# One more fed step per unit, and the low part of a scan's input made on TensorE instead of GpSimd

## What was changed

The number of fed steps of an inner unit goes from two (3 and 7) to three (3, 7 and 11); the very first unit goes from none to one (11), and the last keeps its four. Their spreads are issued earlier, four slots ahead, and GpSimd's products for them always two slots ahead, where that of step 7 was three slots ahead before. GpSimd's subtraction for the low part goes, save for the first unit. In its place ScalarE writes the rounded high part into the stack itself, TensorE computes `uu` minus that part in PSUM by an identity and a negated identity, and ScalarE copies the rest into the stack. The four DMAs per unit that filled the stack go, save for the first unit; of `uu` only the 32 rows that fed steps read are stored. C's products and copies come one slot later. The final part has two calls in another order.

```diff
-FED, FED_LAST = (3, 7), (3, 7, 11, 15)
+FED, FED_LAST = (3, 7, 11), (3, 7, 11, 15)
...
-K_XI, K_DT, K_DP, K_OUT, K_Z, K_MS, K_B, K_C = range(8)
+K_XI, K_DT, K_DP, K_OUT, K_Z, K_MS, K_B, K_LO, K_C = range(9)
...
+        minus = sb("minus", [D, 3 * D], F32R)
...
-                if not (isinstance(w, int) and w == 1):
-                    eng.wait_ge(uu_stored, 16 * (w - 1))
+                eng.wait_ge(uu_stored, 32 * w)
...
-            if s == 10:
-                eng.wait_ge(hi_made, w + 1)
-                if not (isinstance(unit[0], int) and w == 0):
-                    eng.wait_ge(stack_moved, 64 * w)
-                ops.tensor_tensor(lo[:, :], uu, hi[:, :].bitcast(F32), ALU.subtract).then_inc(lo_made, 1)
+        def first_low(eng, ops):
+            eng.wait_ge(hi_made, 1)
+            ops.tensor_tensor(lo[:, :], uu, hi[:, :].bitcast(F32), ALU.subtract).then_inc(lo_made, 1)
...
-                for f in (3, 4):
-                    if cur is not None and s + f in fed_steps(cur) and f == (3 if s + f == FED[0] else 4):
-                        n, g = step_no(cur, s + f), group_of(s + f)
-                        sp.wait_ge(hc_summed, n + 1 - H_RING)
-                        sp.dma_start(hst[(s + f) % H_RING],
-                                     uu_hbm[cur[1], g * GR:(g + 1) * GR, :].unsqueeze(0).to_broadcast([NS, GR, T])) \
-                            .then_inc(uu_spread[fed_turn(cur, s + f)[0]], 16)
...
+                into, f = (cur, s + 4) if s + 4 < STEPS else (nxt, s + 4 - STEPS)
+                if into is not None and f in fed_steps(into):
+                    n, g = step_no(into, f), group_of(f)
+                    sp.wait_ge(hc_summed, n + 1 - H_RING)
+                    sp.dma_start(hst[f % H_RING],
+                                 uu_hbm[into[1], g * GR:(g + 1) * GR, :].unsqueeze(0).to_broadcast([NS, GR, T])) \
+                        .then_inc(uu_spread[fed_turn(into, f)[0]], 16)
...
-                if s == 9:
+                if s == 11:
...
-                if s == 10:
-                    move(hi, hi_made, stack_moved, unit, 0)
-                if s == 12:
-                    move(lo, lo_made, stack_moved, unit, 1)
...
-                sp.wait_ge(u_made, unit_no(unit) + 1)
-                sp.dma_start(uu_hbm[unit[1]], uu).then_inc(uu_stored, 16)
-            def move(src, made, moved, unit, k):
...
-                sp.wait_ge(made, w + 1)
+                sp.wait_ge(u_made, w + 1)
+                sp.dma_start(uu_hbm[b, FED_ROWS:P - 2 * GR], uu[FED_ROWS:P - 2 * GR, :]).then_inc(uu_stored, 16)
+                sp.wait_ge(dl_stored, 16 * w + 16)
+                sp.dma_start(uu_hbm[b, P - 2 * GR:P], uu[P - 2 * GR:P, :]).then_inc(uu_stored, 16)
+            def move(src, made, k):
+                sp.wait_ge(made, 1)
...
-                    if (k, side) == (0, 1):
-                        sp.wait_ge(dl_stored, 16 * w + 16)
-                    if (k, side) == (1, 1) and not (isinstance(w, int) and w == 0):
-                        sp.wait_ge(uu_stored, 16 * w)
-                    sp.dma_start(stack[b][k * D:(k + 1) * D, side * T:(side + 1) * T].bitcast(F32),
-                                 src[side * D:(side + 1) * D, :].bitcast(F32)).then_inc(moved, 16)
+                    sp.dma_start(stack[0][k * D:(k + 1) * D, side * T:(side + 1) * T].bitcast(F32),
+                                 src[side * D:(side + 1) * D, :].bitcast(F32)).then_inc(stack_moved, 16)
...
-                    move(hi, hi_made, stack_moved, (0, 0), 0)
+                    move(hi, hi_made, 0)
...
-                    move(lo, lo_made, stack_moved, (0, 0), 1)
+                    move(lo, lo_made, 1)
+                if k == 2:
+                    store_inputs((0, 0))
...
-            pool_share(pool, nc.gpsimd, (0, 0), 10)
+            first_low(pool, nc.gpsimd)
...
-                for f in (2, 3):
-                    if cur is not None and s + f in fed_steps(cur) and f == (2 if s + f == FED[0] else 3):
-                        k, turn = fed_turn(cur, s + f)
-                        pool.wait_ge(uu_spread[k], 16 * turn)
-                        nc.gpsimd.tensor_tensor(hst[(s + f) % H_RING], hst[(s + f) % H_RING], brep[cur[1]], ALU.mult) \
-                            .then_inc(fed, 1)
+                if cur is not None and s + 2 in fed_steps(cur):
+                    k, turn = fed_turn(cur, s + 2)
+                    pool.wait_ge(uu_spread[k], 16 * turn)
+                    nc.gpsimd.tensor_tensor(hst[(s + 2) % H_RING], hst[(s + 2) % H_RING], brep[cur[1]], ALU.mult) \
+                        .then_inc(fed, 1)
...
+                    for part_, sign in enumerate((0.0, -1.0, 0.0)):
+                        nc.scalar.activation(minus[:, part_ * D:(part_ + 1) * D], cst[0:D, IDN:IDN + D], ACT.Copy,
+                                             scale=sign)
...
-                if s == 9:
+                if s == 10:
...
-                    act.wait_ge(stack_moved, 64 * w)
-                    act.wait_ge(lo_made, w)
-                    nc.scalar.copy(hi[:, :], uu).then_inc(hi_made, 1)
+                    for side in range(2):
+                        made = nc.scalar.copy(stack[b][0:D, side * T:(side + 1) * T], uu[side * D:(side + 1) * D, :])
+                    made.then_inc(hi_made, 1)
...
-                for kind, dst, half, at in ((K_B, brep[b], 0, 12), (K_B, brep[b], 1, 12), (K_C, crep[b], 0, 13),
-                                            (K_C, crep[b], 1, 14)):
+                if s == 13:
+                    for half, src in enumerate(prep_bank):
+                        act.wait_ge(prep_mm, prep_no(unit, K_LO, half))
+                        for side in range(2):
+                            at = side * T + half * H
+                            kept = nc.scalar.copy(stack[b][D:2 * D, at:at + H], src[side * D:(side + 1) * D, :])
+                        kept.then_inc(prep_read, 1)
+                for kind, dst, half, at in ((K_B, brep[b], 0, 12), (K_B, brep[b], 1, 12), (K_C, crep[b], 0, 14),
+                                            (K_C, crep[b], 1, 15)):
...
-                if s in (12, 13):
-                    half = s - 12
+                if s == 12:
+                    pe.wait_ge(hi_made, w + 1)
+                    for half, dst in enumerate(prep_bank):
+                        n = prep_no(unit, K_LO, half)
+                        pe.wait_ge(prep_read, n - 2)
+                        nc.tensor.matmul(dst[:, :], ident, uu[:, half * H:(half + 1) * H], start=True, stop=False)
+                        for side in range(2):
+                            at = side * T + half * H
+                            last = nc.tensor.matmul(dst[:, :], minus[:, D - side * D:3 * D - side * D],
+                                                    stack[b][0:D, at:at + H], start=False, stop=(side == 1))
+                        last.then_inc(prep_mm, 1)
+                if s in (13, 14):
+                    half = s - 13
...
+                if s == 13:
+                    pe.wait_ge(uu_stored, 32 * w + 32)
...
-                    if t == (DIRECT if begins else 0):
-                        if begins:
-                            pe.wait_ge(sel_done, 1)
-                        pe.wait_ge(stack_moved, 64 * unit_no(unit) + 64)
+                    if begins and t == DIRECT:
+                        pe.wait_ge(sel_done, 1)
+                        pe.wait_ge(stack_moved, 64)
+                    if t == 0:
+                        pe.wait_ge(prep_read, prep_no(unit, K_LO, 1))
```

More of the change, by code:

```diff
@@ L67 @@
             14: (15, 16)}
-PER_BLOCK = 25
+PER_BLOCK = 29
 ARENA = 33000
@@ L109, in fed_steps @@
     if isinstance(unit[0], int) and unit == (0, 0):
-        return ()
+        return FED[2:]
     return FED_LAST if isinstance(unit[0], int) and unit == (BLOCKS - 1, 1) else FED
 def fed_no(unit, s):
-    return 4 * unit[0] + (2 * unit[1] - 1 + fed_steps(unit).index(s))
+    return 6 * unit[0] + (3 * unit[1] - 1 + FED_LAST.index(s))
 def fed_turn(unit, s):
-    k = fed_steps(unit).index(s)
-    return k % 2, 2 * unit[0] + (unit[1] + k // 2)
+    k = FED_LAST.index(s)
+    if k % 2 == 0:
+        return 0, 4 * unit[0] + (2 * unit[1] + k // 2)
+    return 1, 2 * unit[0] + (unit[1] + k // 2)
 def driven_no(unit, s):
@@ L129, in driven_no @@
         return done
-    return 2 * (STEPS - 2) * unit[0] + ((STEPS - 2) * unit[1] + 2 + done)
+    return 2 * (STEPS - 3) * unit[0] + ((STEPS - 3) * unit[1] + 2 + done)
 def first_no(i, b):
-    return PER_BLOCK * i + (2 if b else -11)
+    return PER_BLOCK * i + (2 if b else -13)
 def prep_no(unit, kind, k=0):
@@ L149, in prep_no @@
     if kind == K_MS:
-        return first_no(i, b) - 5
+        return first_no(i, b) - 7
     if kind == K_OUT:
         return first_no(i + 1, b) + 5 - b
-    at = {K_XI: k, K_DT: 2, K_DP: 3 - b + k, K_Z: 6 - b + k, K_B: 9 - b + k, K_C: 11 - b + k}[kind]
+    at = {K_XI: k, K_DT: 2, K_DP: 3 - b + k, K_Z: 6 - b + k, K_B: 9 - b + k,
```

(13 more changed lines are left out.)

## What the kernel has to compute

```python
def mamba_block(x, inproj, convw, convb, xproj, dtw, dtb, Alog, Dp, outw):
    xi, z = jnp.split(x @ inproj.T, 2, axis=-1)          # DI = 128 channels
    ...                                                  # causal convolution over 4 taps
    xi = jax.nn.silu((xc + convb[None, :, None]).transpose(0, 2, 1))
    dbc = xi @ xproj.T
    delta = jax.nn.softplus(dbc[..., :DTR] @ dtw.T + dtb)
    Bm = dbc[..., DTR:DTR + N]                           # N = 16 states per channel
    Cm = dbc[..., DTR + N:]
    A = -jnp.exp(Alog)
    dA = jnp.exp(delta[..., None] * A)
    bx = (delta * xi)[..., None] * Bm[:, :, None, :]
    def step(h, t):
        da, b_, c = t
        h = da * h + b_
        return (h, jnp.einsum('bdn,bn->bd', h, c))
    ...
    return (y + Dp * xi) * jax.nn.silu(z) @ outw.T
```

## Where the time went without the edit

| | |
|---|---|
| time, median of 3 runs | 610.69 us (610.68 to 611.54) |
| the profiled execution: time, span | 612.03 us, 610.2 us |
| VectorE (DVE) busy | 539.0 us (88%) |
| GpSimd (POOL) busy | 484.3 us (79%) |
| TensorE (PE) busy | 448.4 us (73%) |
| ScalarE (ACT) busy | 328.4 us (54%) |
| from 300 to 355 us: DVE, POOL, PE, ACT busy | 52.71, 51.01, 40.08, 32.60 of 55.00 us |
| DMA share, granted TensorE clock, 300 to 355 us | 0.93, 0.84 |

### One profiled run, no edit

How to read it: one execution, slowest core, us unless ns; L and a number is a source line. 1 busy time by engine, 2 the same in 40 slices (tenths; PEclk the granted TensorE clock), 3 DMA queues, 4 the chain that set the end, 5 groups by cost and what they waited for, 6 DMA issues and landing times.

```text
span 610.2 us, 6316 instructions
## 1 busy us (share of the span) xinstructions
PE 448.4 (73%) x1786; PEld 173.1 (28%) x1786; DVE 539.0 (88%) x524; ACT 328.4 (54%) x454; POOL 484.3 (79%) x231
## 2 busy tenths in 40 slices
PE   4579886676877668776758677666679726999995
PEld 2246322221222223222212222222244213233432
DVE  5656978899999999999999999999998999689684
ACT  1348877486557547755854686476744522222121
POOL 5432659989979997997999799889968966466881
PEclk9997996888788697879788886978779866899998
DMA  7712947997987899799879989997987879048001
GB/s 111 41 55 73 226 119 210 231 240 203 227 210 192 245 199 238 187 242 217 191 219 220 226 198 250 211 196 201 238 212 188 220 184 233 21 101 193 2 1 35
DMA packets 34182, 106.90 MB, mean 175 GB/s; under 512 B 6384, under 2 KB 8432, under 8 KB 34032
## 3 DMA queue, kind: packets, MB, share of 16 engines
q1 hardware_dynamic: 33648, 106.11, 72.5%
q0 software_dynamic: 512, 0.53, 2.6%
HBM read 89.32 MB, written 8.91 MB: 161 GB/s over the span
## 4 chain that ended last, share of the span: by engine, by line
DVE 27%; issue 27%; PE 23%; POOL 10%; DMA 5%; ACT 5%; DVEq 1%; SPq 1%; POOLq 0%; ACTq 0%
DVE u L1359 13%; PE u L1929 8%; DVE arena L1377 6%; POOL arena L686 6%; DVE arena L1373 3%; DMA stack<-lo 2%; PE y L1730 2%; DMA arena<-dl_hbm 1%; PE p_bank L1546 1%; POOL arena L507 1%; POOL arena L658 1%; PE u L1756 1%; ACT arena L1013 1%; DMA arena<-in_table,idx_u 1%; POOL arena L502 1%
## 5 line engine op out<-in xcount | busy, mean ns | idle before, releaser
L686 POOL TENSOR_TENSOR arena<-arena 128x1024 f32<-128x1024 f32 x128 | 301.0, 2365 | 39.8 <-DVE arena L1377 29.2
L1377 DVE TENSOR_TENSOR_SCAN arena<-arena,u 128x1024 f32<-128x1024 f32 x112 | 256.1, 2287 | 17.6 <-ACT arena L1013 6.2
L1013 ACT ACTIVATE arena<-arena,a_cur 128x1024 f32<-128x1024 f32 x110 | 125.8, 1147 | 102.4 <-DMA arena<-dl_hbm 102.1
L1756 PE MATMUL u<-stack,sel 128*128 128x512 f32 x216 | 103.7, 567 | 98.4 <-DVE arena L1377 83.0
L1359 DVE TENSOR_TENSOR u<-u,arena 128x1024 f32<-128x1024 f32 x112 | 135.3, 1208 | 4.5 <-PE u L1573 3.0
L1756 PEld LDWEIGHTS u<-stack,sel 128*128 128x128 f32 x216 | 41.1, 225 | 187.2 <-DVE arena L1377 136.6
L1730 PE MATMUL y<-arena,cst 128*32 128x512 f32 x512 | 81.5, 726 | 12.7 <-POOL arena L686 12.7
L1929 PE MATMUL u<-arena 128*64 128x512 f32 x256 | 59.3, 607 | 1.0 <-DVE arena L1499 1.0
L721 POOL TENSOR_TENSOR arena<-arena 128x1024 f32<-128x1024 f32 x12 | 28.3, 2363 | 14.1 <-PE u L1929 14.1
L692 POOL TENSOR_TENSOR arena<-arena 128x1024 f32<-128x1024 f32 x16 | 37.9, 2372 | 1.5 <-DMA arena<-uu_hbm 1.4
L1373 DVE TENSOR_TENSOR_SCAN arena<-u,arena 128x1024 f32<-128x1024 f32 x16 | 36.4, 2273 | 0.0
(11 more groups left out here) (378 smaller groups left out, 696.0 us busy)
## 6 DMA issues: line engine op xcount, KB each, us to landing
arena<-dl_hbm SPq DMA_DIRECT2D x126, 512.0 KB, 5.7
arena<-uu_hbm SPq DMA_DIRECT2D x16, 512.0 KB, 6.9
arena<-x_hbm SPq DMA_DIRECT2D x16, 512.0 KB, 11.9
dl_hbm<-arena SPq DMA_DIRECT2D x8, 512.0 KB, 4.7
stack<-hi SPq DMA_DIRECT2D x16, 256.0 KB, 6.9
stack<-lo SPq DMA_DIRECT2D x16, 256.0 KB, 8.2
uu_hbm<-arena SPq DMA_DIRECT2D x7, 512.0 KB, 5.0
wraw<-in_wpack SPq DMA_DIRECT2D x4, 385.5 KB
```

Of the source, the lines that this page charges most:

```text
L686: nc.gpsimd.tensor_tensor(hst[t % H_RING], hst[t % H_RING], crep[unit[1]], ALU.mult).then_inc(hc_done, 1)
L1013: nc.scalar.activation(decay, dta[t % A_RING], ACT.Exp, scale=a_cur[:, g:g + 1]).then_inc(dta_ready, 1)
L1377: nc.vector.tensor_tensor_scan(hst[s % H_RING], dta[s % A_RING], u_pair[s % 2][:, :], 0.0, ALU.mult, ALU.add).then_inc(scan_done, 1)
L1756: last = nc.tensor.matmul(u_pair[t % 2][:, half * H:(half + 1) * H], sel[:, SEL + g * P:SEL + (g + 1) * P], stack[b][:, o:o + H], start=Tr ...
```

## Forecast, written ahead of the run

VectorE was taken to set the pace, with GpSimd close behind (52.71 and 51.01 of 55.00 us busy). Fed-step savings of 1.33 us nearly cancelled against waits; a likely 2 us first-unit loss and TensorE's tenths led to 612.5 us, 604 to 619.

## Measured

New time over old: 1.011, so slower.

The changed kernel took 617.97 us (median of 5 runs, 616.75 to 618.88), the kernel before 610.69 us beside it (610.39 to 613.4): a ratio of 1.011, with a 95% interval of 1.0084 to 1.0135. So it became slower by 7 us.

The account below looks back on a forecast made before the run.

Parts of the forecast that it names:

- GpSimd's waits: VectorE waiting for GpSimd's product of step 11: 1.25 us in each of six units, more in the first unit.
- TensorE's term: TensorE's crowded last slots: four or so microseconds more work per unit, which can add some tenths of a microsecond each.
- the extra fed step would pay nothing in the inner units: Six units: 1.33 us saved on VectorE, 1.25 us given back waiting for step 11's product; about 0.1 us left per unit.
- The first unit: GpSimd's wait for ScalarE's logarithm, 7.0 us before, partly delays step 11's product: VectorE loses up to 5.7 us net, likely 2.
- The moved DMAs were off the path: The DMAs that the change moves: claimed to be off the path, with no time given for them.

## Looking back

### Why the prediction had the direction and GpSimd's waits right, and the size wrong

- **The main cause of the 7 us is the low part's new products on TensorE: in two of the eight units, the third and the seventh, they come late and run largely at half clock, ahead of inputs that VectorE needs.** They must wait until ScalarE has copied B out of their PSUM banks, and the inputs of step 14, which need nothing of theirs, stand behind them in the queue. VectorE waited 4.6 and 5.3 us for TensorE in these two units; they grew by 4.20 and 4.81 us, more than the whole 6.7 us between the two profiled executions. For the seventh unit this is shown. ScalarE is late there because of the last gate's SiLU and its two table loads (3.6 us), which stand in this unit alone; with them moved ahead by one slot, VectorE had no wait for TensorE there, the unit took 55.63 us instead of 61.28, and the ratio was 1.002 (0.9988 to 1.0051) instead of 1.011 (1.0084 to 1.0135). With the SiLU left late but the low part's products put behind the inputs of step 14, that unit took 57.05 us: there the place in the queue is what makes ScalarE's lateness VectorE's. The kernel as a whole gained nothing clear from that (1.0088, 1.0052 to 1.0123), since the third unit kept a wait of 3.61 us. The third unit's wait isn't explained in full: it was gone in other profiled executions, also in the one with the SiLU moved, so part of that fall in the ratio may be the third unit's.
- **The step that failed is TensorE's term, "some tenths of a microsecond per unit".** It counted the new matmuls as work and not as a wait, and at one speed. As work the estimate of about 4 us was good: 3.4 us from the first product to the inputs behind it in a unit without a wait, and it costs nothing there. But in the seventh unit, behind an idle time of 4.25 us, the granted clock was 0.52 instead of 1.00, and the same products took 6.3 us. Of the waits of 4.68 and 3.57 us for the inputs right behind the products some 3.3 and 2.5 us are the clock, an estimate from the same instructions at full clock, and the rest is the late start. Waits for TensorE came to 9.9 us in all, where a few tenths per unit had been allowed for.
- **That the extra fed step would pay nothing in the inner units was right, to a few tenths.** The prediction had GpSimd make nine products between the end of step 4's scan and the product of step 11, and VectorE wait 1.25 us, against 1.33 saved. The waits measured 1.21 to 1.46 us in six units (the second to the seventh), and units without a wait for TensorE took 54.83 to 54.92 us; with two fed steps they took 54.68 to 54.70. When the product of step 7 and its spread were both put ahead of step 4's C (with the SiLU moved too), the waits fell to 0.3 us or less and four units took 53.75 to 54.17.
- **The first unit was right as a mechanism**: the prediction had GpSimd's wait for ScalarE there make the product of step 11 late, and called 2 us of loss likely. VectorE waited 3.88 us for the product against 1.33 saved, and without the fed step the stretch from that unit's step 10 to the next unit's step 3 took 30.61 us instead of 32.98. Against the kernel before, though, only half a microsecond of it remained by the next unit (the lead over the kernel before shrank from 1.49 to 0.94 us), as other waits of 2.3 us that the first unit had before are not there in the changed kernel.
- **"The moved DMAs were off the path" left out the one that was added.** The third fed step's spread of 512 KB runs just ahead of those for which ScalarE waits: ahead of the rounded high part's copy ScalarE waited 3.83 to 5.00 us for one of them in the second to the seventh unit, and 1.73 to 2.61 with two fed steps. With two fed steps and the low part left on TensorE the kernel took 0.9959 (0.9923 to 0.9995) of the time before: 1.5 points less than with three, though the fed step's own saving and wait cancel out in the inner units. So the low part's move does not cost 7 us by itself; the loss needs the third fed step beside it, which costs 2.4 us in the first unit and likely adds to the lateness in the third and the seventh. The three fed steps with the low part back on GpSimd were not run, nor was any kernel with the four removed DMAs put back.
- **The whole**: the terms added up to about 2 us more, 612.5; measured were 7 us more, 617.97, inside the range. What stays open is when the third unit has its wait. The profiled executions of the changed kernel and of the one with the later low part had it, and four others with three fed steps hadn't. The loads of the next block's weights make the products of that unit some 1.5 us later, but leaving them out besides the earlier SiLU changed no time (1.0016 against 1.002), so they aren't shown to be its cause.
- The Trainium skill, "TensorE: Matmul & The Clock Gate", section "Step-by-step: what each phase is for", says that only weight loads are pulled ahead and that matmuls stay in program order. The trace of the changed kernel agrees: in the seventh unit the inputs of step 14 started at 450.85 us, after the last of the products, though the scan of step 12 that they wait for had been done since 443.89 (441.60 plus 2.29).

### What to carry to other kernels

Before a matmul is put into a queue, look at what it waits for and at what stands behind it: a product that waits for a slower engine holds up inputs that are ready, and the clock can fall as well (0.52 instead of 1.00 here, which by the estimate made most of the wait). A swap that leaves an engine's total work unchanged can still lose, when the new work has a deadline and the old had none; count what the queue holds between the last event it waits for and the deadline. And when work moves to an engine with idle time, check the unit where that engine is latest, not its mean.

### What the runs showed of the hardware

- The granted clock of TensorE was 0.52, close to the lower of its two levels (1.2 and 2.4 GHz), in the stretch of the changed kernel where it had stood idle for 4.25 us before the low part, and 1.00, the upper one, where it had stood for 1.41 us (the fifth unit) or 0.90 us (the seventh with the SiLU moved ahead). The products by the identity took 2.05 and 2.07 us for a pair in the first case and 1.13 in the fifth unit. In the third unit, after 2.75 us of idle time, the first pair took 1.19 us and the second 2.07: the clock fell while they ran.
- A table load on ScalarE took 1.28 us, and the next instruction started 1.30 us after the load's start (436.69 to 437.99). The Trainium skill, "ScalarE: Activation LUTs", section "What ACT_TABLE_LOAD costs", gives about 1283 ns for the load and about 1380 ns of drain for each switch; here the load agrees, and the drain doesn't show between the load and its neighbours.
